# A GNN layer: source rows of six columns fetched, and output rows of four columns stored, by single-row DMAs of SyncE

### What is the reference?

```python
def _L0_gnn_ref(feat, r_feat, src, dst, W1, b1, W2s, b2s, W2d, b2d, attn):   # H = 2, F = 32
    feat_src = (feat @ W2s + b2s).reshape(n, H, F)
    feat_dst = (feat @ W2d + b2d).reshape(n, H, F)
    en = feat_src[src]
    ev = feat_dst[dst]
    e = jax.nn.leaky_relu(en + ev, negative_slope=NEG_SLOPE)
    e = jnp.sum(e * attn, axis=-1, keepdims=True)
    m = segment_max(e, dst, n)
    ee = jnp.exp(e - m[dst])
    denom = segment_sum(ee, dst, n)
    alpha = ee / jnp.maximum(denom[dst], 1e-09)
    msg = jax.nn.softmax(en * r_feat * alpha, axis=-1)
    g_agg = segment_sum(msg, dst, n)
    return (feat + jnp.sum(g_agg, axis=1)) @ W1 + b1
...
h = jnp.maximum(_layernorm(x, axis=-1), 0.0)      # x: 100000 x 32
x = x + _L0_gnn_ref(h, edge_attr3_2x32, src, dst, ...)   # 25000 edges, dst sorted
```

### What was edited?

`SINGLE` goes from 4 to 6: SyncE fetches the `x[src]` rows of the last six columns, 768 single-row DMAs and not 512. It no longer reads the indices out of `src_idx` a partition at a time (four values); they go through a DRAM tensor into one partition (`single_idx`), and 24 values are loaded at once. A first share of the rows is fetched ahead of the loop over node chunks, and one after each chunk's store. Four node chunks, and not two, are worked before the first edge group (`MBEFORE`). After that loop SyncE brings `scat_idx` of the first four columns into one partition in the same way, waits until the node chunks are stored, and stores these columns' rows with 512 single-row DMAs, with a bounds check that skips NOWHERE. GpSimd leaves these four columns out.

```diff
-    SINGLE = 4
+    SINGLE = 6
     SINGLE0 = C - SINGLE
+    AT_ONCE = 4
+
+    STORED = 4
+    STORED_AT_ONCE = 6
...
-    MBEFORE = 2
+    MBEFORE = 4
...
             load_attr(1)
+
+            sp.wait_ge(s_sorted, 1)
+            sp.wait_ge(s_src[1], 16 * IDX_DMAS[1])
+            sp.dma_start(src_single.rearrange("(p c) w -> p (c w)", c=SINGLE), src_idx[:, SINGLE0:C]).then_inc(s_single_idx, 16)
+            sp.wait_ge(s_single_idx, 16)
+            sp.dma_start(single_idx[0:1, 0:EP * SINGLE], src_single.rearrange("(a p) w -> a (p w)", a=1)).then_inc(s_single_idx, 16)
+            sp.wait_ge(s_single_idx, 32)
+
+            def fetch_rows(share):
+                for q in range(EP // AT_ONCE * share // (M + 1), EP // AT_ONCE * (share + 1) // (M + 1)):
+                    n = AT_ONCE * SINGLE
+                    _, nodes = nc.values_load_multi_w_load_instructions(
+                        single_idx[0:1, q * n:(q + 1) * n], engines=[mybir.EngineType.SP], min_val=0, max_val=N - 1,
+                        skip_runtime_bounds_check_because="src has nodes of x")
+                    for i, v in enumerate(nodes):
+                        p, j = q * AT_ONCE + i // SINGLE, SINGLE0 + i % SINGLE
+                        sp.dma_start(ends[p:p + 1, 0, j, :], x[ds(v, 1), :]).then_inc(s_single, 16)
+
+            fetch_rows(0)
             for m in range(M):
                 u, n = CHUNKS[m]
                 sp.wait_ge(s_done, u + n)
@@
                 if m + XB < M:
                     sp.wait_ge(s_store[m % XB], 32 * (m // XB + 1))
                     move(m + XB, True)
-                if m == 0:
-                    sp.wait_ge(s_sorted, 1)
-                    sp.wait_ge(s_src[1], 16 * IDX_DMAS[1])
-                for p in range(EP * m // M, EP * (m + 1) // M):
-                    _, edges = nc.values_load_multi_w_load_instructions(
-                        src_idx[p:p + 1, SINGLE0:C], engines=[mybir.EngineType.SP], min_val=0, max_val=N - 1,
-                        skip_runtime_bounds_check_because="src has nodes of x")
-                    for j, v in enumerate(edges):
-                        sp.dma_start(ends[p:p + 1, 0, SINGLE0 + j, :], x[ds(v, 1), :]).then_inc(s_single, 16)
+                fetch_rows(m + 1)
+
+
+            sp.wait_ge(s_row, 1)
+            sp.dma_start(scat_single.rearrange("(p c) w -> p (c w)", c=STORED), scat_idx[:, 0:STORED]).then_inc(s_single_idx, 16)
+            sp.wait_ge(s_single_idx, 48)
+            sp.dma_start(single_idx[0:1, 0:EP * STORED], scat_single.rearrange("(a p) w -> a (p w)", a=1)).then_inc(s_single_idx, 16)
+            sp.wait_ge(s_single_idx, 64)
+            for b in range(XB):
+                sp.wait_ge(s_store[b], 32 * len(range(b, M, XB)))
+            for p0 in range(0, EP, STORED_AT_ONCE):
+                e0, e1 = p0 * STORED, min(p0 + STORED_AT_ONCE, EP) * STORED
+                _, nodes = nc.values_load_multi_w_load_instructions(
+                    single_idx[0:1, e0:e1], engines=[mybir.EngineType.SP], min_val=0, max_val=N - 1,
+                    skip_runtime_bounds_check_because="a DMA to NOWHERE is skipped")
+                for i, v in enumerate(nodes):
+                    p, j = p0 + i // STORED, i % STORED
+                    sp.dma_start(out[ds(v, 1), :], base[p:p + 1, j, :], bounds_check="skip_entire_dma").then_inc(s_single_scat, 16)
+            sp.wait_ge(s_single_scat, 16 * EP * STORED)
...
-                    for j in range(c0 + c, c0 + c + m):
+                    for j in range(max(c0 + c, STORED), c0 + c + m):
                         store_rows(scat_idx[:, j:j + 1], base[:, j, :])
-            pool.wait_ge(s_scat, 16 * (C + 2))
+            pool.wait_ge(s_scat, 16 * (C - STORED + 2))
```

More of the change, by code:

```diff
@@ L156, in gnn_kernel @@
         scat_idx = sb("scat_idx", [EP, C], i32)
+        single_idx = sb("single_idx", [1, EP * SINGLE], i32)
         fix_f = sb("fix_f", [EP, 2])
@@ L289, in gnn_kernel @@
         dst_sorted = nc.dram_tensor("dst_sorted", [EP * C, 1], i32, kind="Internal").ap()
+        src_single = nc.dram_tensor("src_single", [EP * SINGLE, 1], i32, kind="Internal").ap()
+        scat_single = nc.dram_tensor("scat_single", [EP * STORED, 1], i32, kind="Internal").ap()
         attr_sorted = nc.dram_tensor("attr_sorted", [EP * C, HF], fp32, kind="Internal").ap()
@@ L307, in gnn_kernel @@
         s_single = sem("s_single")
+        s_single_idx = sem("s_single_idx")
         s_again = sem("s_again")
@@ L390, in gnn_kernel @@
         s_scat = sem("s_scat")
+        s_single_scat = sem("s_single_scat")
         s_softmax = sem("s_softmax")
```

### What does the profiler show before the change?

How to read it: one execution, slowest core, us unless ns; L and a number is a source line. 1 busy time by engine, 2 the same in 40 slices (tenths; PEclk the granted TensorE clock), 3 DMA queues, 4 the chain that set the end, 5 groups by cost and what they waited for, 6 DMA issues and landing times.

```text
span 747.6 us, 7698 instructions
## 1 busy us (share of the span) xinstructions
PE 313.8 (42%) x1873; PEld 251.4 (34%) x1873; DVE 487.7 (65%) x751; ACT 183.5 (25%) x278; POOL 562.0 (75%) x592
## 2 busy tenths in 40 slices
PE   0055558565446464745547374554213122217100
PEld 0054346454234453544436263442101111117000
DVE  4854887867685969596876777865776656662000
ACT  0312223212142333323242424312212222220000
POOL 6777777777777777777777777777777777677777
PEclk9995698695668878686969697866555555555555
DMA  1897234134131323222131212100000000000000
GB/s 36 257 258 157 69 70 124 39 99 123 14 104 34 83 55 82 57 69 69 26 84 14 69 14 69 42 10 8 8 9 9 12 12 11 10 12 13 12 12 10
DMA packets 27331, 42.33 MB, mean 57 GB/s; under 512 B 14326, under 2 KB 23779, under 8 KB 24029
## 3 DMA queue, kind: packets, MB, share of 16 engines
q1 hardware_dynamic: 6104, 32.30, 15.1%
q0 software_dynamic: 18752, 9.00, 7.9%
q10 hardware_dynamic: 2430, 0.54, 0.3%
HBM read 26.39 MB, written 16.04 MB: 57 GB/s over the span
## 4 chain that ended last, share of the span: by engine, by line
POOL 73%; issue 25%; POOLq 1%; DMA 0%; SPq 0%; DVE 0%; PE 0%
POOL ends L521 48%; POOL out_dram L585 25%; POOLq L585 1%; DMA dst_ext<-in_dst_dram 0%; SPq L458 0%; POOLq L533 0%; DVE cont L898 0%; SPq L430 0%; DVE downs L900 0%; SPq L455 0%; PE ps_te L729 0%; DVE unsorted L902 0%; POOLq L534 0%; POOLq L596 0%; POOLq L582 0%
## 5 line engine op out<-in xcount | busy, mean ns | idle before, releaser
L585 POOL DMA_INDIRECT out_dram<-ends,scat_idx x196 | 191.1, 975 | 62.4 <-issue 62.1
L521 POOL DMA_INDIRECT ends<-in_x_dram,dst_idx x196 | 186.6, 952 | 59.7 <-issue 59.7
L521 POOL DMA_INDIRECT ends<-in_x_dram,src_idx x192 | 181.7, 946 | 60.4 <-issue 57.9
L775 PE MATMUL ps_te<-ident,xce 128*128 128x128 f32 x98 | 27.5, 435 | 139.4 <-DVE xce L1080 122.6
L754 PE MATMUL ps_om<-w_blocks,htm 128*125 128x128 f32 x400 | 73.3, 310 | 0.0
L775 PEld LDWEIGHTS ps_te<-ident,xce 128*128 128x128 f32 x98 | 17.5, 217 | 146.6 <-DVE xce L1080 125.0
L754 PEld LDWEIGHTS ps_om<-w_blocks,htm 128*125 128x125 f32 x400 | 62.6, 198 | 0.0
L800 PE MATMUL ps_te<-ident,ends 128*128 128x128 f32 x49 | 15.7, 394 | 96.2 <-ACT ends L683 91.6
L741 PE MATMUL ps_tm<-ident,xcm 125*128 125x125 f32 x200 | 34.3, 299 | 46.1 <-DVE xcm L1037 35.2
L1045 DVE TENSOR_TENSOR xm<-ps_om,xm 125x512 f32<-125x512 f32 x50 | 32.6, 684 | 22.7 <-PE ps_om L754 22.7
L637 ACT ACTIVATE htm<-ps_tm 128x500 f32<-128x500 f32 x50 | 29.4, 588 | 70.4 <-PE ps_tm L741 70.4
(11 more groups left out here) (199 smaller groups left out, 824.1 us busy)
## 6 DMA issues: line engine op xcount, KB each, us to landing
xm<-in_x_dram SPq DMA_DIRECT2D x12, 896.0 KB
out_dram<-xm SPq DMA_DIRECT2D x12, 896.0 KB
ends<-in_x_dram SPq DMA_DIRECT2D x512, 0.1 KB
er<-in_edge_attr_2x_dram SPq DMA_DIRECT2D x1, 3696.0 KB
ends<-in_x_dram,dst_idx POOLq DMA_INDIRECT x196, 2.5
out_dram<-ends,scat_idx POOLq DMA_INDIRECT x196, 2.1
ends<-in_x_dram,src_idx POOLq DMA_INDIRECT x192, 2.5
er<-in_edge_attr_2x_dram SPq DMA_DIRECT2D x1, 2048.0 KB, 10.4
```

The source lines that it names most:

```text
L521: nc.gpsimd.indirect_dma_start(ends[:, side, j, :], None, x, bass.IndirectOffsetOnAxis(ap=idx[:, j:j + 1], axis=0)).then_inc(done, 16)
L585: nc.gpsimd.indirect_dma_start(out, bass.IndirectOffsetOnAxis(ap=idx, axis=0), of, None, bounds_check=N - 1, oob_is_err=False).then_inc(s_ ...
L775: t = nc.tensor.transpose(ps_te[:, o * EP:(o + 1) * EP], flat(xce[:, side, c + a * G:c + (a + 1) * G, :]), ident[0:EP, 0:EP])
```

### What were the times without the change?

| what | value |
|---|---|
| time, median of 3 (lowest, highest) | 749.14 us (748.39, 749.42) |
| the profiled execution's own time | 749.23 us |
| its span | 747.6 us |
| busy PE / DVE / ACT / POOL | 42% / 65% / 25% / 75% |
| chain that ended last | POOL 73%, issue 25% |
| of it by line | L521 (gathers) 48%, L585 (row stores) 25% |
| mean granted TensorE clock | 0.698 |

### What was expected?

GpSimd was taken to bound the kernel end to end by its gathers, row stores and their issue time; 749.1 - 7.7 = 741.5 us if nothing else takes over the end. Predicted 742 us, range 738 to 788.

### What happened to the run time?

Run time went up by 0.51%.

The changed kernel takes 752.44 us (median of 6 runs, 750.83 to 754.4) against 748.42 us for the kernel before in the same comparison: a ratio of 1.0051, 95% interval 1.0039 to 1.0062. It is slower by 4.0 us. The profiled execution has a span of 752.7 us, 5.1 us more than before.

What follows compares the result with a forecast made beforehand.

Steps and rivals of the forecast that it cites:

- VectorE's lateness: VectorE's edge groups: start 20 to 50 us later, at most 28 us late at the last; at worst a few us show.
- the gain on GpSimd: GpSimd's chain: two gathers at 1.26 us and four stores at 1.29 us come off, 7.7 us in all.
- 0.45 us for each single-row DMA: SyncE's queue: estimated pace of its 768 fetches and 512 stores with 24 indices to a load, against 0.56 us before.
- fetches ending near 490 us: SyncE: start near 70 us, 346 us of fetches, some 73 us for chunk moves and waits for their stores.
- stores near 730 us: SyncE: 512 row stores take 230 us after the fetches, ending some 10 us inside GpSimd's end.
- The feared way to a slower kernel: SyncE: single-row DMAs stay at 0.56 us or bounds check adds 0.1 us each; SyncE ends last near 785 us.
- the forecast direction: Whole kernel: chances 0.54 faster, 0.08 the same, 0.38 slower.
- 25 us of slack: Block 1's rows from VectorE: lie ready some 25 us before their store on GpSimd.
- The term that was counted: VectorE: edge groups start later but have two node chunks fewer beside them; at most 28 us late at the last.
- the term that made the difference: VectorE's waits for chunk loads behind SyncE's new work: the prediction gave them no size.
- SyncE's first fetch near 70 us: SyncE's start of row fetches: near 70 us, because the index round trip stands behind the big loads.

### Why was the prediction wrong?

**The main cause of the measured outcome.** VectorE comes 37 us late with the first finished rows of the second block of edges (577.5 us after the change, 540.4 before), and GpSimd, 7.6 us earlier than before, runs out of rows and stands 12.65 us, where 0.3 us lie before every other store. Behind that wait the rest of GpSimd's chain follows without another gap to speak of. 12.65 - 0.3 - 7.6 = 4.7 us is nearly all of the 5.1 us by which the profiled span grew; the medians differ by 4.0 us. VectorE's lateness is 36.0 us at the start of its last edge group (541.1 against 505.1 us), in these parts. Working four node chunks and not two ahead of the edges leaves 10.5 us there: the kernel before with only that changed. Placing the first share of SyncE's row fetches (48 of the 768) ahead of the store of chunk 0 and of every load behind it, and each later share one chunk earlier with it, adds 23.0 us on top: with the shares one place later the last group starts at 518.1 us and not 541.1, and the kernel takes 741.0 us (ratio to before 0.9898, 0.9882 to 0.9915). The other 2.5 us go with the rest of SyncE's new work. With two chunks ahead and the shares placed as in the change, the last group starts at 518.7 us and the kernel takes 741.4 us (0.9905, 0.9888 to 0.9921). So either part without the other fits into the slack of some 25 us; both together don't.

**What was right: the gain on GpSimd.** The prediction priced the two gathers and four stores taken off GpSimd at 7.7 us, so 741.5 us where nothing else takes over. GpSimd came to the end of block 0 7.6 us earlier, and the three runs in which VectorE is in time with the change's stores in place took 741.0 to 741.4 us, 7.2 to 7.8 us less than the kernel before beside them.

**What was right, by sizes that offset each other: SyncE.** The prediction had 0.45 us for each single-row DMA, fetches ending near 490 us and stores near 730 us. A fetch took 0.45 us; the fetches ended at 513.9 us, since chunk moves, waits for their stores and the gaps before each share came to (513.9 - 69.8) - 768 x 0.453 = 96 us and not 73. A store took 0.40 us, bounds check included, so the last was issued at 726.2 us. The feared way to a slower kernel, SyncE ending last at 785 us, did not happen. The measured 752.4 us lies within the stated 738 to 788 us only because the range was drawn wide for that; the kernel got slower by another mechanism, and the forecast direction was wrong. With the 512 single-row stores given back to GpSimd the kernel took 753.1 us (1.0066, 1.0048 to 1.0084), as slow as with them.

**The step that failed: VectorE's lateness.** The prediction had the edge groups start 20 to 50 us late, at most 28 us left at the last group, 25 us of slack, so at worst a few us to show. The start was 51.5 us late (124.5 against 73.0 us), the slack was 566.1 - 540.4 = 25.7 us, as priced, but 36.0 us were left at the last group. The term that was counted, the four chunks ahead, came out smaller than its 28 us; the term that made the difference, VectorE's waits for chunk loads behind SyncE's new work, was put at nothing:

- A node chunk worked alone takes far more of VectorE's time line than its busy time. The four stood 24 to 26 us apart before the first group, since VectorE, ScalarE and TensorE take turns in one chunk. The busy time of VectorE by stretch (busy us (x instructions), granted TensorE clock, DMA share, GB/s), the kernel before and then the changed one, from 75 to 125 us:

```profile
75.00:125.00 50.00, 41.21 (x40) 0.76 0.31 79
```

```profile
75.00:125.00 50.00, 25.18 (x19) 0.62 0.30 75
```

  VectorE is half idle where it was at work for 82% of the stretch; 2.5 us of that are the first wait for a chunk load. The granted clock of TensorE is 0.62 of full speed there and not 0.76 (0.66 in the kernel before with four chunks ahead), and VectorE's waits for TensorE's product of a node chunk grow from 22.7 to 42.6 us over the whole run. This much the prediction allowed for. With only the four chunks ahead changed the start was 50.2 us late and the last group 10.5 us, so VectorE made good 40 us, 31 of them between the ninth and the last group, where it had one node chunk to work and not three.

- The waits for chunk loads were missing from the sum. The prediction named SyncE's start near 70 us but did not follow what stood behind it. SyncE's queue instructions of the kernel before, the store of chunk 0 and the load of chunk 3:

```profile
52.47 0.77 SPq L473 DMA_DIRECT2D out_dram<-xm  x2
67.06 0.76 SPq L471 DMA_DIRECT2D xm<-in_x_dram  x2
```

  In the changed kernel they went out at 91.6 and 96.7 us. Part of that is the index round trip: with it kept and the shares one place later the store goes out at 70.1 us and the load at 76.6. The first share makes up the rest. From there the periods of SyncE (share, store, wait, load) are 29.6 us with 48 fetches and 41 us with 72. The shorter ones are no shorter than the 27 to 29 us that the kernel before began with, at 40 fetches, so the late start is not made good, and VectorE, four chunks ahead, wants chunks 3 to 7 every 23 to 30 us (by the kernel before with four ahead, where it never waits for one). The load of chunk 6 stands behind a share of 72 fetches and goes out at 196.9 us; with the shares one place later it goes out at 165.5. In the changed kernel, VectorE's timeline, the starts of node chunks 3, 4 and 6:

```profile
103.20 2.29 DVE L1065 TENSOR_REDUCE ps_few<-xm 125x64 f32<-125x2048 f32 x1 [2.46 <-DMA xm<-in_x_dram]
...
132.48 2.29 DVE L1065 TENSOR_REDUCE ps_few<-xm 125x64 f32<-125x2048 f32 x1 [5.53 <-DMA xm<-in_x_dram]
...
203.90 2.29 DVE L1065 TENSOR_REDUCE ps_few<-xm 125x64 f32<-125x2048 f32 x1 [11.88 <-DMA xm<-in_x_dram]
```

  The difference to the kernel before with four chunks ahead is 1.3 us at the first edge group, 21.1 at the fifth, 24.3 at the ninth and 25.5 at the last: most of it comes with these waits (20.7 us in four, all before 204 us) and it is never given back, as from then on both kernels do the same work at nearly the same pace. With two chunks ahead the same late loads cost no wait at all, as chunk 3 is then wanted at 106.2 us and not at 100.7: the two parts of the change cost together what neither costs alone.

**The index round trip.** The prediction put SyncE's first fetch near 70 us because the index DMA stands behind the big loads. It was issued at 26.82 us and its successor at 65.25; the profile gives that wait as 38.1 us. The first fetch followed at 69.8 us. The Trainium skill ("DMA: Bandwidth & Descriptors", section "Queues, rings and completion order") says that descriptors are consumed in ring order on each DMA engine and that SyncE has one row of such rings; this trace agrees with its 38.1 us, where the like DMA of the `scat_idx` values, issued at 513.94 us with no big load ahead of it, was waited for 1.1 us. The round trip holds back chunk 0's store, but nothing of it shows in the time: with the round trip kept and only the shares moved the kernel takes 741.0 us, with round trip and single fetches left out 741.2 us.

### What carries over to other kernels?

Work handed to an idle engine's queue is not free when that queue also carries the loads and stores of a pipeline: write down for each load when it went out and when it is wanted, before and after, and put the new work behind the first store and reload and not ahead. Stages that were interleaved hide each other's latencies, so two units moved out of the interleaving delay the next stage by their pitch when alone (24 us each here), not by their busy time; how much of that is made good later has to be followed group by group (50 us became 10.5). And delays are compared with the slack at the point where the bounding engine needs the result, for the whole change at once: the four chunks ahead alone left the last group 10.5 us late, the rest of the change without them 13.7 us, and the two together 36.0 us, more than their sum and more than the slack of 25.7 us, because only together did they make VectorE wait for chunk loads.

### What did the runs show of the hardware?

Single-row stores from SyncE are a little cheaper than single-row fetches, even with a bounds check. The queue instructions of SyncE in the changed kernel, first the fetches, then the stores (duration ns min/median/max, first and last start us):

```profile
L519 SPq DMA_DIRECT2D ends<-in_x_dram x768: 224/227/288, 69.8 to 513.7; - x192
```

```profile
L546 SPq DMA_DIRECT2D out_dram<-ends x512: 73/78/265, 519.6 to 726.0; - x171
```

The instruction itself takes 78 ns and not 227 (medians), yet the pace is 0.40 against 0.45 us, so most of a store's time lies outside the instruction. What that is the runs don't show, nor which difference makes stores cheaper: source and destination kind, bounds check and a quieter DMA system all differ between the two.

Fetches whose indices are read in lots of 24 and from one partition go at 0.45 us each, and those with lots of four at 0.56 us. In the kernel before, SyncE's timeline across the border of two lots of four:

```profile
69.58 0.23 SPq L508 DMA_DIRECT2D ends<-in_x_dram  x1
69.99 0.23 SPq L508 DMA_DIRECT2D ends<-in_x_dram  x1
71.01 0.27 SPq L508 DMA_DIRECT2D ends<-in_x_dram  x1
```

Within a lot they start 0.41 us apart, across the border 1.02 us, so a load of indices adds 0.61 us. The Trainium skill ("DMA: Bandwidth & Descriptors", section "Latency and other measured facts") gives about 600 ns as the least that a load of registers takes, and the trace agrees. By these rows a lot of four makes 0.41 + 0.61 / 4 = 0.56 us a fetch, as measured, and an estimate for a lot of 24 is 0.41 + 0.61 / 24 = 0.44 us, where the changed kernel shows 0.45.
